# Where the attention layer's target rows are gathered: in the node stage before it instead of in the attention stage

## The edit

`gin_nodes` stores its result over x1, and SyncE counts each group once it has landed (`x2_landed`). GpSimd no longer copies windows: ScalarE copies two of the four and VectorE the other two. GpSimd instead gathers the target rows of each edge step, as soon as the groups that the step needs (`groups_needed`, computed with four small instructions in the first stage) have landed. Of the 49 steps, 15 are kept in SBUF, and 34 go through a ring of three buffers to a DRAM table `x2_dst`. `gat_rows` gathers sources only; SyncE loads the 34 steps back by plain DMA. The buffers of x1 and q1 shrink from 12 and 8 to 10 and 7.

```diff
+KEPT = 15
+RING = 3
@@ gin_nodes
-        IN, QN, WIDE = 12, 8, 4 * W
+        IN, QN, WIDE = 10, 7, 4 * W
...
-                sp.dma_start(rows(K["x2"], q), x[:, q % IN, :]).then_inc(so[(N0 + q) % 3], 16)
+                sp.dma_start(rows(K["x1"], q), x[:, q % IN, :]).then_inc(so[(N0 + q) % 3], 16)
+
+            def landed(q):
+                sp.wait_ge(so[(N0 + q) % 3], 16 * ((N0 + q) // 3 + 1))
+                sp.sem_inc(S["x2_landed"], 1)
...
         @block.gpsimd
         def _(pool):
-            regs = [pool.alloc_register(f"gin_win{j}") for j in range(GROUP)]
-            for q in range(Q):
-                at = offsets(pool, regs, K["win_row"], q * GROUP, EDGES_PAD)
-                if q >= 2:
-                    pool.wait_ge(S["node_win_turned"], N0 + q - 1)
-                for j in range(GROUP):
-                    ins = pool.tensor_copy(tile(win[:, q % 2, :], j), Z[:, bass.ds(at[j], P)])
-                ins.then_inc(S["node_win"], 1)
+            def gather(t):
+                last = pool.value_load(K["groups_needed"][0:1, t * GROUP + GROUP - 1:(t + 1) * GROUP], min_val=1, max_val=GROUPS)
+                pool.wait_ge(S["x2_landed"], 1)
+                pool.wait_ge(S["x2_landed"], last)
+                if t >= KEPT + RING:
+                    pool.wait_ge(S["dst_out"][t % RING], 16 * ((t - KEPT) // RING))
+                for j in range(GROUP):
+                    i = t * GROUP + j
+                    out = K["dst_kept"][:, t, :] if t < KEPT else ring[:, t % RING, :]
+                    pool.indirect_dma_start(tile(out, j), None, K["x1"],
+                                            bass.IndirectOffsetOnAxis(K["dst_row"][:, i:i + 1], 0),
+                                            bounds_check=NODES_PAD - 1, oob_is_err=False).then_inc(S["dst_rows"][t % RING], 16)
+
+            def store(t):
+                pool.wait_ge(S["dst_rows"][t % RING], 64 * (t // RING + 1))
+                pool.dma_start(K["x2_dst"][t * P:(t + 1) * P, :], ring[:, t % RING, :]).then_inc(S["dst_out"][t % RING], 16)
+
+            for t in range(STEPS + 1):
+                if t < STEPS:
+                    gather(t)
+                if t - 1 >= KEPT:
+                    store(t - 1)
...
         @block.vector
+            def windows(q):
+                at = offsets(v, regs, K["win_row"], q * GROUP + GROUP // 2, EDGES_PAD)
+                if q >= 2:
+                    v.wait_ge(S["node_win_turned"], N0 + q - 1)
+                for m, j in enumerate(range(GROUP // 2, GROUP)):
+                    ins = v.tensor_copy(tile(win[:, q % 2, :], j), Z[:, bass.ds(at[m], P)])
+                ins.then_inc(S["gin_win_v"], 1)
...
             for q in range(Q + 1):
+                if q + 2 < Q:
+                    windows(q + 2)
                 if q + 1 < Q:
                     places(q + 1)
...
         @block.scalar
+            def windows(q):
...
+                for j in range(GROUP // 2):
+                    ins = act.activation(tile(win[:, q % 2, :], j), Z[:, bass.ds(at[j], P)], ACT.Identity)
+                ins.then_inc(S["node_win"], 1)
...
                 act.activation(zr[:, b, :], pW[b][:], ACT.Identity).then_inc(S["node_zr"], 1)
+                if q + 2 < Q:
+                    windows(q + 2)
@@ gat_rows
-                for m, row in enumerate((K["src_row"], K["dst_row"])):
-                    pool.indirect_dma_start(g[:, k * BOTH + m * GROUP + j, :], None, K["x2"],
...
+                pool.indirect_dma_start(g[:, k * GROUP + j, :], None, K["x1"],
+                                        bass.IndirectOffsetOnAxis(K["src_row"][:, i:i + 1], 0),
...
+        @block.sync
+        def _(sp):
+            for s in range(KEPT, STEPS):
+                k = s % RING
+                if s >= KEPT + RING:
+                    sp.wait_ge(S["gat_normed"], s - RING + 1)
+                sp.dma_start(gd[:, k, :], K["x2_dst"][s * P:(s + 1) * P, :]).then_inc(S["dst_in"][k], 16)
...
-                v.wait_ge(S["gathered"][k], uses[k] + 128 * (s // DEEP + 1))
+                v.wait_ge(S["gathered"][k], uses[k] + 64 * (s // DEEP + 1))
+                if s >= KEPT:
+                    v.wait_ge(S["dst_in"][s % RING], 16 * len([t for t in range(KEPT, s + 1) if t % RING == s % RING]))
```

More of the change, by code:

```diff
@@ L77, in offsets @@
 def offsets(eng, regs, row, first, top):
-    eng.reg_load(regs, row[0:1, first:first + GROUP])
+    eng.reg_load(regs, row[0:1, first:first + len(regs)])
     return [eng.snap(r, min_val=0, max_val=top) for r in regs]
@@ L119, in first_edges @@
         low16 = c.sb("low16", [P, COLS], F16); seg16 = c.sb("seg16", [P, COLS], F16); edge = c.sb("minus_high", [P, COLS])
-        nought = c.sb("e0_nought", [P, W])
+        nought = c.sb("e0_nought", [P, W]); end_row = c.sb("end_row", [P, P])
         g = c.sb("e0_rows", [P, DEEP * GROUP, D]); h = c.sb("e0_h", [P, 2, W]); hT = c.sb("e0_hT", [P, 2, W])
@@ L135, in first_edges @@
         urgent = [(ids[:, 0, :], A["src"]), (ids[:, 1, :], A["dst"]), (prv_i[:], A["prv"])]
-        loads = [(tri[:], A["tri"]), (tri_x[:], A["tri_x"]), (top[:], A["top"]), (K["valid"][:], A["valid"]),
+        loads = [(tri[:], A["tri"]), (tri_x[:], A["tri_x"]), (top[:], A["top"]), (end_row[:], A["end"]), (K["valid"][:], A["valid"]),
                  (typ_i[:], A["etype"]), (kind[:], A["kind"]), (part[:], A["part"]), (emb[:], A["emb"]),
@@ L215, in _ @@
             v.wait_ge(S["prefix"], 1)
+            step(v.tensor_scalar(tmp[:, 0, :], pM[1][:, 0:COLS], float(GROUPS - 1), 1.0, ALU.min, ALU.add))
+            step(v.tensor_copy(K["groups_needed"][:], tmp[:, 0, :]))
             step(v.tensor_tensor_scan(run[:], one[:, 0:COLS], pT[0][:, 0:COLS], 0.0, ALU.mult, ALU.add))
@@ L364, in _ @@
             pe.matmul(pT[1][:, 0:COLS], top[:], first[:], start=True, stop=True)
+            pe.matmul(pM[1][:, 0:COLS], end_row[:], quo[:, 1, :], start=True, stop=True)
             pe.matmul(pM[0][:, 0:COLS], tri[:], first[:], start=True, stop=True).then_inc(S["prefix"], 1)
@@ L1047, in gin_nodes @@
         pW = [c.ps(f"gin_pW{b}", [P, W]) for b in range(2)]; pB = [c.ps(f"gin_pB{b}", [P, W]) for b in range(2)]
-        pV = c.ps("gin_pV", [SPLIT, D])
+        pV = c.ps("gin_pV", [SPLIT, D]); ring = c.sb("gin_dst_rows", [P, RING, W])
         Z = K["sums"]
@@ L1056, in load @@
             def load(q):
-                if q >= IN:
-                    sp.wait_ge(so[(N0 + q - IN) % 3], 16 * ((N0 + q - IN) // 3 + 1))
                 if q >= 4:
@@ L1074, in store @@
                 sp.wait_ge(S["node_xo"], N0 + q + 1)
-                if q >= 3:
-                    sp.wait_ge(so[(N0 + q) % 3], 16 * ((N0 + q) // 3))
-                sp.dma_start(rows(K["x2"], q), x[:, q % IN, :]).then_inc(so[(N0 + q) % 3], 16)
-            for q in range(-5, Q + 3):
+                sp.dma_start(rows(K["x1"], q), x[:, q % IN, :]).then_inc(so[(N0 + q) % 3], 16)
+            def landed(q):
+                sp.wait_ge(so[(N0 + q) % 3], 16 * ((N0 + q) // 3 + 1))
+                sp.sem_inc(S["x2_landed"], 1)
+            for q in range(-5, Q + 5):
                 if 0 <= q + 5 < Q:
@@ L1083, in _ @@
                     load(q + 5)
+                if 0 <= q - 5 < Q:
+                    landed(q - 5)
                 if 0 <= q - 2 < Q:
                     store(q - 2)
-            for k in range(3):
-                sp.wait_ge(so[k], 16 * ((N0 + Q - 1 - k) // 3 + 1))
         @block.gpsimd
         def _(pool):
-            regs = [pool.alloc_register(f"gin_win{j}") for j in range(GROUP)]
-            for q in range(Q):
-                at = offsets(pool, regs, K["win_row"], q * GROUP, EDGES_PAD)
-                if q >= 2:
-                    pool.wait_ge(S["node_win_turned"], N0 + q - 1)
-                for j in range(GROUP):
-                    ins = pool.tensor_copy(tile(win[:, q % 2, :], j), Z[:, bass.ds(at[j], P)])
-                ins.then_inc(S["node_win"], 1)
+            def gather(t):
[4 more added lines that the diff above has]
+                    pool.wait_ge(S["dst_out"][t % RING], 16 * ((t - KEPT) // RING))
+                for j in range(GROUP):
+                    i = t * GROUP + j
[3 more added lines that the diff above has]
+                                            bounds_check=NODES_PAD - 1, oob_is_err=False).then_inc(S["dst_rows"][t % RING], 16)
@@ new lines, in store @@
+            def store(t):
[6 more added lines that the diff above has]
+                    store(t - 1)
+            for k in range(RING):
+                pool.wait_ge(S["dst_rows"][k], 64 * len(range(k, STEPS, RING)))
+                pool.wait_ge(S["dst_out"][k], 16 * len([t for t in range(KEPT, STEPS) if t % RING == k]))
@@ L1100, in _ @@
         @block.vector
         def _(v):
+            regs = [v.alloc_register(f"gin_win_v{j}") for j in range(GROUP // 2)]
+            def windows(q):
[5 more added lines that the diff above has]
+                ins.then_inc(S["gin_win_v"], 1)
@@ L1120, in _ @@
```

(55 more changed lines are left out.)

## What the kernel has to compute

```python
edge_index = jnp.stack([src, dst])
h = jnp.maximum(_layernorm(x), 0.0);  x = x + L0(h, edge_index, edge_type)    # GRU layer, its result is x1
h = jnp.maximum(_layernorm(x), 0.0)
agg = segment_sum(h[src], dst, num_segments=n)                                # L1, the second layer
out = h + agg
x = x + relu((out + (virtual_node + mean(out, axis=0))) @ W)                  # its result is x2
h = jnp.maximum(_layernorm(x), 0.0)                                           # L2, attention, per edge
xt = (h @ W.T + bias).reshape(n, 4, 32)
alpha = leaky_relu(sum(xt * a_src)[row] + sum(xt * a_dst)[col])               # row = src, col = dst
...                                                                           # softmax by target, weighted sum of xt[row]
x = x + out
h = jnp.maximum(_layernorm(x), 0.0);  x = x + L3(h, edge_index, ...)
```

## Where the time went without the edit

| what | value |
|---|---|
| profiled execution, its own time | 3493.05 us |
| its span in the trace | 3491.1 us |
| mean granted TensorE clock | 0.874 |
| busy, share of the span: PE, DVE, ACT, POOL | 80%, 63%, 52%, 68% |
| first and last window copy of the node stage starts at | 1337.5 and 1568.3 us |
| first and last gather of the attention stage starts at | 1579.9 and 2088.4 us |
| last product matmul of the attention stage starts at | 2110.5 us |

### Profiler output for the unedited kernel

The page is one execution under the profiler, slowest core; times in us unless marked ns, Lnnn a source line. Parts: engine busy times, 40 slices in busy tenths (PEclk is TensorE's granted clock), DMA queues, the critical chain, the costliest instruction groups (busy, mean ns, idle before and its releaser), DMA issues. The chain is left out here.

```text
span 3491.1 us, 65843 instructions
## 1 busy us (share of the span) xinstructions
PE 2796.3 (80%) x17102; PEld 2226.7 (64%) x17102; DVE 2210.3 (63%) x7837; ACT 1803.9 (52%) x3880; POOL 2359.5 (68%) x3396
## 2 busy tenths in 40 slices
PE   5887999999995778994676772665557789899899
PEld 4664666566655677883555551554557779877799
DVE  7776777777874445772222226889976666566665
ACT  9994666666664552223444441248862336533233
POOL 6774888899886775666777770444447765577655
PEclk9998999999997998995555555679989999999999
DMA  3222444444436878992111110048877779899999
GB/s 71 59 59 74 142 154 152 153 154 152 152 124 199 252 245 288 374 354 57 51 51 51 51 49 4 1 146 314 314 255 249 254 249 331 301 349 354 313 327 313
DMA packets 400548, 658.19 MB, mean 189 GB/s; under 512 B 60693, under 2 KB 114786, under 8 KB 400178
## 3 DMA queue, kind: packets, MB, share of 16 engines
q1 hardware_dynamic: 362546, 576.85, 47.9%
q0 software_dynamic: 37632, 77.15, 8.6%
HBM read 371.07 MB, written 257.00 MB: 180 GB/s over the span
## 5 line engine op out<-in xcount | busy, mean ns | idle before, releaser
L854 POOL DMA_INDIRECT e_rows<-h,src_row x392 | 398.1, 1016 | 119.3 <-issue 116.9
L1576 POOL COPY s_win<-sums 128x128 f32 x784 | 197.1, 294 | 172.5 <-PE s_pW L1680 150.2
L1211 DVE BATCH_NORM_STATS2 gat_bn<-gat_rows_in 128x6 f32<-128x128 f32 x392 | 80.6, 278 | 364.3 <-DMA gat_rows_in<-x,dst_row 364.3
L932 ACT ACTIVATE e_side_T<-e_pT 128x512 f32<-128x512 f32 x196 | 106.7, 594 | 361.5 <-PE e_pT L981 358.7
L887 DVE TENSOR_TENSOR sums<-sums,e_pS 128x128 f32 x588 | 169.8, 289 | 194.0 <-PE e_pS L973 112.1
L973 PE MATMUL e_pS<-e_hot,e_rows 128*128 128x128 f32 x1176 | 173.5, 293 | 135.1 <-DMA e_rows<-h,src_row 102.8
L973 PEld LDWEIGHTS e_pS<-e_hot,e_rows 128*128 128x128 f32 x1176 | 149.8, 200 | 157.8 <-DMA e_rows<-h,src_row 118.9
L172 POOL DMA_INDIRECT e_rows<-in_x,src_row x196 | 199.6, 1019 | 71.9 <-issue 58.5
L1201 POOL DMA_INDIRECT gat_rows_in<-x,src_row x196 | 195.3, 996 | 70.7 <-issue 59.4
L1281 PE MATMUL gat_pT<-ident,gat_h 128*128 128x128 f32 x392 | 96.4, 428 | 178.2 <-ACT gat_h L1246 178.2
L854 POOL DMA_INDIRECT e_rows<-g,src_row x196 | 195.9, 999 | 59.7 <-issue 56.0
(11 more groups left out here) (314 smaller groups left out, 8692.9 us busy)
## 6 DMA issues: line engine op xcount, KB each, us to landing
e_side_rows<-h SPq DMA_DIRECT2D x196, 256.0 KB
gru_x<-in_x SPq DMA_DIRECT2D x98, 256.0 KB, 2.8
gru_win<-sums SPq DMA_DIRECT2D x392, 64.0 KB, 1.9
x<-gru_x SPq DMA_DIRECT2D x98, 256.0 KB, 2.2
h<-gru_h SPq DMA_DIRECT2D x98, 256.0 KB, 2.0
q<-e_side_out SPq DMA_DIRECT2D x98, 256.0 KB
gin_x<-x SPq DMA_DIRECT2D x98, 256.0 KB, 5.6
gin_q<-q SPq DMA_DIRECT2D x98, 256.0 KB, 5.8
```

The source lines that it names most:

```text
L854: pool.indirect_dma_start(g[:, k * GROUP + j, :], None, table, bass.IndirectOffsetOnAxis(K["src_row"][:, i:i + 1], 0), bounds_check=NODES_ ...
L932: act.activation(sT[:, q % 2, :], pT[q % 2][:], ACT.Identity).then_inc(sT_s, 1)
L1576: ins = pool.tensor_copy(tile(win[:, q % 2, :], j), Z[:, bass.ds(at[j], P)])
```

## On the chip

New time over old: 0.9764, so faster.

The kernel after takes 3410.61 us (median of 4 runs, 3406.02 to 3416.57) against 3493.04 us before in the same comparison: a ratio of 0.9764, 95% interval 0.9748 to 0.9779, or 82 us less. The profiled execution after has a span of 3413.8 us, 77.3 us less than the 3491.1 us of before.

What follows compares the result with a forecast made beforehand. GpSimd's gathers were taken to pace the attention stage, with ScalarE next if the clock rose; 3491.7 - 220 + 80 = 3352 us. Predicted 3355 us, with 3310 to 3435 us holding it 8 times in 10.

Steps and rivals of the forecast that it cites:

- That GpSimd's eight gathers set the step of before, and that four would no longer set it: Attention stage: eight gathers take 10.4 us a step, 510 us over 49 steps; four a step leave 5.2 us.
- The clock would rise once TensorE was busy without a gap: Attention stage: clock rises from 0.50, ScalarE bounds a step at 5.7 to 6 us, saving about 220 us; held likelier.
- Should the clock stay low, TensorE would hold the step at 7.2 to 7.8 us, and 140 us would be saved: Attention stage, clock staying at 0.50: TensorE holds the step and the saving is about 140 us; no separate chance given.
- The node stage would grow by 80 us: Node stage, TensorE and DMA taken as full: gathered rows 50 us, table stores 24 us, tail some 10 us.
- a tail behind the last group: End of the node stage: the last step waits for the last group, so some 10 us follow.
- VectorE had room: Node stage: VectorE busy 46 of 60 us, and two window copies a group add about half a microsecond.
- GpSimd's time about right (295 us): Node stage: gathers 255 us and some 40 us for 34 stores, as long as the lengthened stage.
- The sum: Whole kernel: 3491.7 - 220 + 80 = 3352 us, for the likelier, higher clock.

## Looking back

### Why the prediction came out as it did

The main cause of the 82 us is that the attention stage no longer waits for GpSimd's gathers. Before, eight gathers a step at 1.3 us set a step of 10.4 us; with four, the step fell to 7.0 us on the mean and the stage from 531.7 to 365.2 us, 166 us less; VectorE's wait for gathered rows fell from 364.3 to 14.7 us. TensorE at its lower clock then set the step. The node stage, which took the other four gathers over, grew by 80 us, from 242.4 to 322.4 us. With the gathers left out of the node stage the kernel took 3350.4 us instead of 3410.6: they cost 60 us there, and GpSimd's unchanged price of 1 us busy a gather is only moved, not saved.

**That GpSimd's eight gathers set the step of before, and that four would no longer set it: right.** Four gathers need 5.2 us a step, and after the change GpSimd waits 72.9 us for buffers.

**The clock would rise once TensorE was busy without a gap: wrong, and the step that failed.** It was forecast that ScalarE would then hold the step at 5.7 to 6 us and that the stage would save 220 us. TensorE was busy 60 of 60 us, and the granted clock was 0.50 all through but for a few microseconds between 1690 and 1695 us. With four wide bf16 matmuls (512 columns) added to each step the clock was 0.91 to 0.94, the step 5.51 us and the kernel 3335.3 us, 75 us less than after; ScalarE, busy 54 of 60 us, was then next in line, near the forecast 5.7 us; with them in the first half of the steps alone the clock fell from 0.94 to 0.50 behind the last one, with no idle stretch between that was longer than the 0.56 us that TensorE had also stood idle at the high clock. The product of the target rows, of four columns, was the other way to the same end: left out, the step was 5.35 us and the kernel took 3326.1 us at a clock of 0.50 to 0.67. The reasoning had taken the node stage, where a full TensorE has 1.00, as the model for any full TensorE; in this stage other shapes run (transposes, 132 columns, 3 rows of bf16, 4 columns). Which of them keeps the clock low stays open. The Trainium skill, page "TensorE: Matmul & The Clock Gate", section "HAM oscillation — how this bites in real kernels", ties the loss of the full clock to gaps in TensorE's work. This trace doesn't agree: the clock fell to 0.50 around 1694 us and stayed there with TensorE busy 60 of 60 us in the profile, and the measurement decides here.

**Should the clock stay low, TensorE would hold the step at 7.2 to 7.8 us, and 140 us would be saved: the mechanism right, the size a little off.** This was the branch held less likely. The step was 7.15 us at the low clock, a shade below the lower end of that range, and 7.0 us on the mean, and the stage gave 166 us.

**The node stage would grow by 80 us: the sum was met, by luck and not by its terms.** About 70 us were put down to DMA engines that were already full, 50 for the gathered rows and 24 for the stores, and 10 to a tail behind the last group. In the traces the node work grew by 31 us, from 238.3 to 269.8 us, and the tail from 4.1 to 52.6 us. Of the 31 us the gathers and their traffic made only 6 to 12: without the gathers the node work still took 257.9 us, and in three other runs with them 264.3 to 267.8 us. The DMA engines were not at their limit when their share stood at 1.02 and 369 GB/s; with the gathers they moved 375 to 402 GB/s in the same stage. The other 20 us go with the window copies on VectorE and ScalarE. The prediction said that VectorE had room: it has, by busy time (49 of 60 us), but both engines stand still in front of the window copies of most groups, for a total of 55 us between 1400 and 1580 us in the run without gathers, and TensorE stands idle in front of the product that reads the windows. What they stand still for is not shown; the program loads the window offsets into registers there. The tail is GpSimd's own pace: 196 gathers and 34 stores took it 291 us from 1365.0 to 1655.7 us with 1.9 us of waiting for groups, it starts 25 us into the stage, and the node work ends at 1610 us. So GpSimd's own path, 25 + 291 us and 7 us to the stage's end, gives the whole 322 us, and the growth of the node work lies hidden under it. The prediction had GpSimd's time about right (295 us) but set it against a stage that DMA would have lengthened to as much, so that it fell off the path.

**The sum.** Forecast were 220 us saved and 80 us given; measured were 166 saved and 80 given, and in the profiled executions some 9 us more in stretches that the change hardly touches (+2.8 ahead of the node stage, +6.4 behind the attention stage), which is about what runs with the same code there differ by (5 and 6 us). The kernel took 3410.6 us instead of the forecast 3355 us because the clock stayed low. By the prediction's own terms for the low clock (140 us saved, 80 us given) it would have taken about 3432 us.

### What to carry to other kernels

When the engine that sets a stage is relieved, the price of the next one has to be taken at the clock that the trace shows for that stage's own shapes, and a higher clock is to be bought or tested, not assumed: here a full TensorE stayed at 0.50, and extra matmuls of no use to the result made the kernel 75 us faster. Work that is moved to a stage whose engine is free is hidden only as far as it fits between that engine's earliest start and the stage's end; the serial issue time of the gathers (1.3 us each here) and their stores (0.9 us) against that gap gives the tail at once. And where copies at register offsets change engines, look in the trace for a stand still in front of them (here up to 1 us a group, its cause not isolated), and don't count the copy alone.

### What the runs showed of the hardware

- The granted clock can stay at 0.50 under a TensorE that the profile shows busy all of the 280 us from 1700 to 1980 us. Four bf16 matmuls of 512 columns added to each step brought it to 0.91 to 0.94, although TensorE then had gaps (57 of 60 us busy); where they were left out of the second half of the steps, it was back at 0.50 in the next row of the profile (1810 to 1820 us). Which property of the added matmuls does it, these runs don't tell apart.
- A DMA share of 1.02 at 369 to 374 GB/s was not the limit: with gathers beside the plain loads and stores the share was 1.03 to 1.05 at 375 to 402 GB/s. The Trainium skill, page "DMA: Bandwidth & Descriptors", section "Where 436 GB/s comes from", puts the ceiling of the ports to SBUF at about 435 GB/s; the highest window here, 402 GB/s, lies below it and agrees.
- Gathers beside a DMA share of about 1.0 nearly kept GpSimd's pace: until 1606 us those into the kept buffers took a mean of 1019 ns each and those into the ring 1068 ns, against 996 ns in the quiet attention stage (share 0.2 to 0.3).
